# PNA tiles awaited in second halves, and a new order in relational attention

### What does this kernel compute?

```python
def _pna_layer(h, src, dst, ...):
    msg = jnp.concatenate([h[src], h[dst]], axis=1) @ WM + bM
    s = jax.ops.segment_sum(msg, dst, num_segments=n)
    mean_sq = jax.ops.segment_sum(msg * msg, dst, num_segments=n) / denom
    mx = jnp.where(has, jax.ops.segment_max(msg, dst, num_segments=n), 0.0)
    mn = jnp.where(has, jax.ops.segment_min(msg, dst, num_segments=n), 0.0)
...
def _rgat_conv(x, src, dst, etype, W, Q, K, b):
    xw = jnp.einsum('ni,rio->rno', x, W)
    qn = jnp.einsum('rno,roh->rnh', xw, Q)
    kn = jnp.einsum('rno,roh->rnh', xw, K)
    alpha = jax.nn.leaky_relu(qn[etype, dst] + kn[etype, src], NEG_SLOPE)
    amax = jax.ops.segment_max(alpha, dst, num_segments=n)
    ex = jnp.exp(alpha - amax[dst])
    denom = jax.ops.segment_sum(ex, dst, num_segments=n)
    attn = ex / (denom[dst] + 1e-16)
    out_j = xw[etype, src].reshape(-1, H, hc // H)
    agg = jax.ops.segment_sum(attn[:, :, None] * out_j, dst, num_segments=n)
    return agg.reshape(n, hc) + b
```

### What does the change do?

In PNA, ScalarE shifts the next pair's near sources ahead of the first bank of messages, and VectorE waits for its last running sum to end before each one-hot tile of the second half. In relational attention ScalarE's two exponentials change places, and the decays' one comes after the copies of the transformed rows; VectorE waits for each of the two separately. VectorE masks the kinds ahead of the score picking, and five one-hot tiles that stood together before the scores now lie between the score steps.

```diff
@@ -1051,7 +1051,7 @@
                 act.sem_inc(gathering, 1)
                 load_kind(v, u + 1)

-            def take_transformed(v, u, h, bias=None):
+            def take_across(v, u, bias=None):

                 for k, out in enumerate(transformed):
                     act.wait_ge(kinds_done, u * 2 + k + 1)
@@ -1062,11 +1062,19 @@
                     else:
                         ins = nc.scalar.activation(across[0:v.W, some], out, ACT.Identity, bias=bias)
                     ins.then_inc(across_ready, 1)
+
+            def land_transformed(v, u, h):
+
                 act.wait_ge(straightened, u + 1)
                 act.wait_ge(msgs_free, u + 1)
                 nc.scalar.activation(gath[:, h, BIGB - v.n:, 0:v.W], psO[0][:, 0:v.n * v.W].rearrange(
                     "p (j f) -> p j f", j=v.n), ACT.Copy).then_inc(picked_in, 1)
                 act.wait_ge(picked_in, u + 1)
+
+            def take_transformed(v, u, h, bias=None):
+
+                take_across(v, u, bias)
+                land_transformed(v, u, h)

             def relational_attention(key):
                 a, v, qv, rv = RGAT, ATTN, dst_scores(RGAT.QW), run_rows(RGAT.W, BIGB)
@@ -1090,14 +1098,16 @@

                 def weights(b, h):
                     act.wait_ge(scores_ready, b * 2 + h + 1)
-                    nc.scalar.activation(by_head(decay_flat)[:, :, :, 1:],
-                                         bc(decay[:, :, :].unsqueeze(2), [P, a.H, a.D1, BIGB]),
-                                         ACT.Exp).then_inc(msgs_ready, 1)
                     nc.scalar.activation(by_head(msgs_flat)[:, :, a.D, 1:].rearrange("p k j -> p j k"), expo[:, :, :],
                                          ACT.Exp).then_inc(msgs_ready, 1)
                     act.wait_ge(rows_turned, b * 2 + h + 1)
                     act.sem_inc(rows_free, 1)
                     act.sem_inc(msgs_free, 1)
+
+                def decays():
+                    nc.scalar.activation(by_head(decay_flat)[:, :, :, 1:],
+                                         bc(decay[:, :, :].unsqueeze(2), [P, a.H, a.D1, BIGB]),
+                                         ACT.Exp).then_inc(msgs_ready, 1)

                 def turn_runs(b, h):
                     act.wait_ge(runs_scanned, b * 2 + h + 1)
@@ -1113,7 +1123,10 @@
                     turn_rows(b, h)
                     weights(b, h)
                     if more:
-                        take_transformed(v, u + 1, 1 - h)
+                        take_across(v, u + 1)
+                    decays()
+                    if more:
+                        land_transformed(v, u + 1, 1 - h)
                     if hots:
                         next_sources(v, u + 2)
                         take_sources(v, u + 2)
@@ -1187,10 +1200,10 @@
                     act.sem_inc(picked_free, 1)

                 def pair_messages(b, more):
-                    first_banks(b, 0)
                     if more:
                         act.wait_ge(onehot_ready, b * T + T)
                         next_near(b + 1, *near_of)
+                    first_banks(b, 0)
                     fill_banks(b, 0, 1)
                     free_rows(b, 0, 1)
                     land_picked(b)
@@ -1568,6 +1581,9 @@
                         q = q_flat[:, i, at:at + a.R * LED]
                         st.do(scan(q, stay_flat[:, some], q, 0.0, ALU.mult, ALU.add))
                         one_hots(1)
+                    one_hots(1)
+                    if more:
+                        mask_kinds(v, u + 1)
                     st.add(V.tensor_copy(qlast[:, :].rearrange("p (i c) -> p i c", i=2), q_by_column[:, :, :, n]))
                     tt(one_of, bc(iota_f[:, 0:REL].unsqueeze(2), [P, REL, n]),
                        bc(extra_now[:, :].unsqueeze(1), [P, REL, n]), ALU.is_equal)
@@ -1578,22 +1594,21 @@
                     st.wait()
                     dve.sem_inc(q_free, 1)
                     st.do(V.tensor_reduce(expo[:, :, :], q_picked.rearrange("p k r j -> p j k r"), AX.X, ALU.add))
-                    one_hots(1)
-                    if more:
-                        mask_kinds(v, u + 1)
-                    one_hots(RING)

                     dve.wait_ge(landed[h], (b + 1) * 16 * (n - v.n))
                     dve.wait_ge(picked_in, u + 1)
                     dve.sem_inc(gathering, 1)
                     tt(score[:, :, :], expo[:, :, :], gath[:, h, :, F:F + a.H], ALU.add)
+                    one_hots(1)
                     st.do(V.scalar_tensor_tensor(score[:, :, :], score[:, :, :], 0.2, score[:, :, :], ALU.mult, ALU.max))
+                    one_hots(2)
                     for k in range(a.H):
                         st.add(scan(maxrun[:, k, 1:], negs_now[:, :], score[:, :, k], maxrun[:, k, 0:1], ALU.add, ALU.max))
                     st.wait()
                     st.add(V.tensor_tensor(expo[:, :, :], score[:, :, :], maxrun[:, :, 1:].rearrange("p k j -> p j k"),
                                            ALU.subtract))
                     tt(decay[:, :, :], maxrun[:, :, 0:n], maxrun[:, :, 1:], ALU.subtract)
+                    one_hots(2)
                     st.do(V.scalar_tensor_tensor(decay[:, :, :], decay[:, :, :], 0.0,
                                                  bc(negs_now[:, :].unsqueeze(1), [P, a.H, n]), ALU.min, ALU.add))
                     dve.sem_inc(scores_ready, 1)
@@ -1602,13 +1617,14 @@
                     st.add(V.tensor_copy(by_column(msgs_flat)[:, :, 0], by_column(rows_flat)[:, :, n]))
                     copy(maxrun[:, :, 0:1], maxrun[:, :, n:])

-                    dve.wait_ge(msgs_ready, u * 2 + 2)
+                    dve.wait_ge(msgs_ready, u * 2 + 1)
                     dve.wait_ge(rows_turned, u + 1)
                     dve.sem_inc(gathering, 1)
                     m4 = by_head(msgs_flat)[:, :, :, 1:]
                     for k in range(a.H):
                         tt(m4[:, k, 0:a.D, :], gath_turned[:, k, :, :], bc(m4[:, k, a.D:, :], [P, a.D, n]), ALU.mult)
                         one_hots(2)
+                    dve.wait_ge(msgs_ready, u * 2 + 2)
                     dve.wait_ge(runs_turned, u + 1)
                     dve.sem_inc(gathering, 1)
                     for k in range(a.H):
@@ -1833,7 +1849,10 @@
                                 st.wait(st.n - 1)
                             st.add(V.scalar_tensor_tensor(rv[:, h, j, 2 * F:], before[:, 2 * F:],
                                                           cont_now[:, h * n + j:h * n + j + 1], mv[:, F:], ALU.mult, ALU.add))
-                            for _ in range((2 if j < 5 and not h else 1) if one_hots and s < T else 0):
+                            hots = (2 if j < 5 and not h else 1) if one_hots and s < T else 0
+                            if h and hots:
+                                st.wait()
+                            for _ in range(hots):
                                 one_hot(ring, near, b + 1, s)
                                 s += 1
                         finish_block(h)
```

### What does the profiler show before the change?

How to read it: one execution, slowest core, us unless ns; L and a number is a source line. 1 busy time by engine, 2 the same in 40 slices (tenths; PEclk the granted TensorE clock), 3 DMA queues, 4 the chain that set the end, 5 groups by cost and what they waited for, 6 DMA issues and landing times.

```text
span 7875.1 us, 297693 instructions
## 1 busy us (share of the span) xinstructions
PE 5080.5 (65%) x120793; PEld 4485.9 (57%) x121017; DVE 6079.5 (77%) x17879; ACT 2205.9 (28%) x4874; POOL 5312.0 (67%) x5039
## 2 busy tenths in 40 slices
PE   3766566765677747676477765766636666548874
PEld 3766456764677637676476753545424544436663
DVE  6877678886788868888588876888866888847775
ACT  0100023332233323333133331444432444401110
POOL 4677667773677727777277763777756777647776
PEclk9888788887888878888788887877768777779997
DMA  2233235442455524454144542333323333323332
GB/s 98 72 83 77 71 119 172 173 172 84 142 173 173 172 72 154 172 173 170 56 170 173 173 167 70 80 89 89 89 73 98 91 91 90 91 68 86 93 88 70
DMA packets 302008, 908.83 MB, mean 115 GB/s; under 512 B 115863, under 2 KB 116840, under 8 KB 272280
## 3 DMA queue, kind: packets, MB, share of 16 engines
q1 hardware_dynamic: 92744, 593.45, 20.0%
q0 software_dynamic: 162592, 177.08, 12.0%
q10 hardware_dynamic: 46512, 136.47, 5.2%
HBM read 343.79 MB, written 562.03 MB: 115 GB/s over the span
## 4 chain that ended last, share of the span: by engine, by line
POOL 45%; issue 20%; DVE 18%; PE 11%; DMA 3%; ACT 1%; DVEq 1%; SPq 0%; ACTq 0%; POOLq 0%
POOL msgs L578 30%; POOL gath L578 14%; PE psA L804 4%; DVE rows L1359 3%; DVE msgs L1348 3%; PE psH L783 3%; DVE nodes L1513 2%; PE psA L914 1%; DVE psA L1359 1%; DVE expo L1580 1%; POOL nodes L578 1%; DVE msgs L1266 1%; DVE msgs L1686 1%; DVE qsel L1575 1%; DVE Z L1266 1%
## 5 line engine op out<-in xcount | busy, mean ns | idle before, releaser
L578 POOL DMA_INDIRECT msgs<-pna_table,srci x2240 | 2489.3, 1111 | 1041.2 <-issue 681.1
L769 PE MATMUL psH<-Z,msgs 128*128 128x64 bf16 x44800 | 2229.8, 199 | 898.6 <-DVE msgs L1348 891.6
L769 PEld LDWEIGHTS psH<-Z,msgs 128*128 128x128 bf16 x44800 | 2176.3, 102 | 72.1 <-issue 23.1
L769 PE MATMUL psH<-QN,msgs 128*128 128x64 bf16 x22400 | 2203.1, 199 | 0.0
L769 PEld LDWEIGHTS psH<-QN,msgs 128*128 128x128 bf16 x22400 | 2081.5, 102 | 0.0
L578 POOL DMA_INDIRECT gath<-rgat_table,reli x1288 | 1333.3, 1035 | 479.2 <-issue 377.9
L783 PE MATMUL psH<-Z,msgs 128*128 128x64 bf16 x22400 | 1160.4, 199 | 382.2 <-DVE msgs L1348 380.5
L1348 DVE TENSOR_SCALAR msgs<-gath 128x1024 bf16<-128x1024 bf16 x2800 | 1230.6, 447 | 206.1 <-PE psH L769 186.7
L783 PEld LDWEIGHTS psH<-Z,msgs 128*128 128x128 bf16 x22400 | 1088.5, 102 | 470.3 <-DVE msgs L1348 455.2
L1830 DVE SCALAR_TENSOR_TENSOR rows<-rows,negs_now,psA 128x128 f32<-128x128 f32 x3136 | 1063.1, 339 | 283.4 <-ACT gath L987 220.3
L1834 DVE SCALAR_TENSOR_TENSOR rows<-rows,cont_now,psA 128x128 f32<-128x128 f32 x3136 | 1062.9, 339 | 0.0
(11 more groups left out here) (374 smaller groups left out, 9931.8 us busy)
## 6 DMA issues: line engine op xcount, KB each, us to landing
runs<-rows SPq DMA_DIRECT2D x224, 1792.0 KB
gath<-in_pna_near ACTq DMA_DIRECT2D x116, 512.0 KB
runs<-rows SPq DMA_DIRECT2D x56, 1008.0 KB
msgs<-pna_table,srci POOLq DMA_INDIRECT x2240
runs<-rows SPq DMA_DIRECT2D x28, 924.0 KB
qx<-rgat_spread SPq DMA_DIRECT2D x56, 448.0 KB
runs<-rows SPq DMA_DIRECT2D x28, 896.0 KB
gath<-rgat_table,reli POOLq DMA_INDIRECT x1288
```

Source lines behind the costliest of these rows:

```text
L578: pool.indirect_dma_start(dst, None, table, bass.IndirectOffsetOnAxis(ap=idx, axis=0), **({} if bound is None else dict(bounds_check=bound ...
L769: last = nc.tensor.matmul(psH[:, c * w:(c + 1) * w], hots[s % RING][:, c * P:(c + 1) * P], part[:, s, :], start=False, stop=False)
```

### What were the times without the change?

| | us |
|---|---|
| time, median of 3 (lowest to highest) | 7883.36 (7879.08 to 7894.72) |
| profiled execution, its own time | 7876.85 |
| its span | 7875.1 |
| VectorE (DVE) busy | 6079.5 (77%) |
| GpSimd (POOL) busy | 5312.0 (67%) |
| TensorE (PE) busy | 5080.5 (65%) |
| ScalarE (ACT) busy | 2205.9 (28%) |
| chain that ended last | POOL 45%, issue 20%, DVE 18%, PE 11% |

### What happened to the run time?

The edit saved 2.4% of the run time.

The kernel now takes 7697.49 us (median, 7693.41 to 7702.87) against 7885.72 us before: ratio 0.9761, 95% interval 0.9744 to 0.9778. That is 188 us less (175 to 202 us). The median before is that of four executions, one more than in the table of the kernel before.

A forecast was written before the change was run, and what follows sets the result against it. The prediction took GpSimd's gathers to bound PNA, and VectorE and ScalarE to set the relational stage's pace, with GpSimd's slack capping the gain. Sum: 7883 - 80 (relational) - 30 (PNA) = 7773 us, range 7695 to 7840 us.

The forecast's parts named there:

- Relational attention, forecast 80 us: Relational stage: moving the decays' exponential behind saves 1.4 us in each of 56 half blocks, 80 us in all.
- the decays' exponential leaves the loop: Relational attention: products need only the weights' exponential (0.39 us), so putting the decays' one behind takes about 1.7 us per half block.
- GpSimd's slack of 1.8 us a half block: Relational attention: GpSimd waits only 1.8 us of its 32.4 us per half block, so 1.4 us is counted.
- The early masks and the five tiles between score steps move VectorE work without adding any: Relational attention: VectorE's reordered masks and one-hot tiles leave the scores ready when they were; no saving counted.
- that ScalarE gives back behind both exponentials: Relational attention: GpSimd stood 2.33 us for a buffer that ScalarE returns only behind both exponentials.
- PNA, forecast 30 us: PNA stage: VectorE's waits before about six tiles per pair loosen GpSimd's gathers; a quarter of 123 us counted, 30 us.
- 1.1 us per pair lost in second halves: PNA: GpSimd's descriptors lose roughly this beside VectorE's tiles; all recovered over 112 pairs would give 123 us.
- a tile after a wait may hold GpSimd just as long: PNA second halves: waited one-hot tiles may still delay GpSimd's descriptors equally, so only a quarter, 30 us, is counted.
- The near-source copy, forecast nothing: PNA: ScalarE's earlier copy only helps VectorE, which is not the limit there; no saving counted.
- The other side: Slower case: PNA loses 1 us per pair (+112 us), relational returns only 28 us, 7967 us; chance of slower 0.07.

### Why was the prediction right in its direction, and which sizes were off?

**The main causes.** Of the 188 us, 98 us come from PNA's waits, shown by the kernel with these alone (7763.43 us, ratio 0.9875). About 81 us come from relational attention, shown by the kernel with that part alone (7806.27 us, 0.9897), where the split of the exponentials reaches its full size only with the early masks. The product of the two ratios is 0.9773, the measured one 0.9761. The forecast of 7773 us missed by 76 us, 68 of them in PNA; the measured time lies 2 us inside the lower end of the forecast range, so it is in part luck that the range held.

**Relational attention, forecast 80 us, measured 81 us: the sum right, its reasoning incomplete.** The forecast said that the decays' exponential leaves the loop (1.7 us in each of 56 half blocks), capped by GpSimd's slack of 1.8 us a half block, and counted 1.4 us. The size held: GpSimd's wait for the buffer fell from 101.3 to 19.3 us in the full change, and its gather group got 70.0 us shorter. Two steps on the way there failed, so it is luck in part that the sum came out.

- "The early masks and the five tiles between score steps move VectorE work without adding any": this was taken to mean that they bring nothing. With the exponentials apart alone the kernel gained 25 us: VectorE's wait ahead of the products fell by 91.7 us, and within this stage its wait for places in the ring of one-hot tiles rose by 64 us (23.9 to 88.0), because TensorE was still in its product of the masked kinds (6 to 7 us) when the next tiles needed places. Adding the early masks took that second wait away and made it 90 us. The masks alone, with the spread tiles, cost 17 us. That the spread tiles add nothing was right.
- GpSimd was said to stand for the buffer "that ScalarE gives back behind both exponentials". That misread the rows. In each of the 48 waits of the kernel before, GpSimd's gather resumed 0.81 to 0.94 us after the start of the first exponential, which takes 1.79 us, and so before the second one. With the exponentials apart alone it resumed just as long after the start of the other one, and GpSimd's wait stood at 91.1 us of 101.3. The order does not hold the buffer. GpSimd's wait went when the whole loop got shorter: a half block took 32.3 us before, 31.8 us with the exponentials apart alone and 30.5 us with the early masks too (mean from one decays' exponential to the next).

**PNA, forecast 30 us, measured 98 us: the direction right, the size too small.** The forecast named 1.1 us per pair lost in second halves, 123 us if all came back, and counted a quarter, because "a tile after a wait may hold GpSimd just as long". It does not. Of the descriptors that overlap only tiles of second halves, 165 of 375 took 1.38 us or more before and none over 1.10 us with the waits alone. Beyond 0.944 us each, the undisturbed length, these descriptors took 108 us before and 22 us with the waits (an estimate, counted from the two traces), so about four fifths came back. The rest of the 98 us stays open.

**The near-source copy, forecast nothing: right.** Alone it gave a ratio of 0.9993 (0.9983 to 1.0002); VectorE's 220 us of waits for it became 320 us of waits for messages. Whether it adds some microseconds beside the waits is within the uncertainty and stays open.

**The other side** of the forecast was that waits stretch VectorE's period and GpSimd, in step with it, loses more. VectorE's step with a tile did stretch, from 0.85 us to 1.07 us (487 of 648 tiles with the waits alone) or 1.25 us (161), but neither is longer than GpSimd's undisturbed period of 1.25 us (0.94 us and 0.30 us of issue), and GpSimd gained. VectorE had the time only in part: after the change 38% of the chain runs through VectorE. Whether waits in first halves too would still pay was not tried.

**What is shown and what is argued.** Shown by the kernel with the waits alone: the waits shorten the descriptors. Shown by single rows: a tile that starts within 0.04 us of a descriptor's start can leave it at 0.95 us with the wait, where it took 1.25 us without. Not shown: whether the end of the sum before or merely the later start does this. That a shared port is the reason is the Trainium skill's account ("SBUF — State Buffer", Who interferes with whom); no run here isolates it.

### What carries over to other kernels?

Where two engines collide, ask which of them sets the pace, and try letting the other wait for its own last instruction before each colliding one, so that it is the one that pays. Here, with the waits alone, GpSimd's descriptors got back 86 us (an estimate from the traces), and VectorE paid about 0.2 us more in each of 648 steps. When a wait is taken away, look for the next thing that the freed engine will ask for, and which engine is busy at that time: a split that is worth 25 us alone was worth 90 us once the next wait was moved as well. Test such parts alone and together before you credit one of them.

### What did the runs show of the hardware that was not expected?

The same two instructions, a one-hot tile (128 x 1024, bf16) on VectorE and a 128-row gather descriptor on GpSimd, cost each other more or less with the way the tile starts. Where single tiles come straight behind a running VectorE instruction, a stretch of the trace shows 0.41 us for the tile and 1.40 us for the descriptor, and the periods lock: a descriptor and its gap take 1.70 us, two VectorE steps of 0.85 us. Where VectorE has waited for the instruction before, the descriptor stays at 0.94 to 1.10 us. The tile then takes 0.61 us where it starts about 0.58 us into the descriptor (161 of 648 tiles with the waits alone), and the periods lock at 1.25 us; the other 487 tiles take 0.43 us, in steps of 1.07 us.

A tile that overlaps a descriptor need not cost either of them anything. With the waits alone, 90 descriptors had one tile that started 0.02 to 0.04 us after them; they took 0.94 us and the tile 0.43 us. In the kernel before, 51 had one tile that started 0.00 to 0.02 us after them; they took 1.24 us and the tile 0.42 us.
